# Weight merges of a feed-forward on four 32-row parts of TensorE, four weight rows each, instead of two 64-row parts with eight

**Trace summary.** The page is one execution under the profiler, slowest core; times in us unless marked ns, Lnnn a source line. Parts: engine busy times, 40 slices in busy tenths (PEclk is TensorE's granted clock), DMA queues, the critical chain, the costliest instruction groups (busy, mean ns, idle before and its releaser), DMA issues. The chain is left out here.

```text
span 1276.6 us, 33231 instructions
## 1 busy us (share of the span) xinstructions
PE 1180.1 (92%) x12565; PEld 852.2 (67%) x12565; DVE 963.9 (76%) x1677; ACT 674.7 (53%) x1497; POOL 587.9 (46%) x835
## 2 busy tenths in 40 slices
PE   4798899999999999589999999999999996998994
PEld 4575688778778778356666666666676664754662
DVE  7778656765765775878888888888888885776776
ACT  5854122123113113267788778877877775332673
POOL 1426888888888000543333333333333320815674
PEclk9998899999999999779999999999999999889997
DMA  8605444545545110785656566656666620434661
GB/s 219 160 1 187 123 145 137 173 137 145 168 136 164 47 37 1 113 146 95 96 92 96 98 99 99 99 99 99 99 98 99 97 40 2 116 116 143 196 183 43
DMA packets 111754, 141.82 MB, mean 111 GB/s; under 512 B 10317, under 2 KB 94776, under 8 KB 109380
## 3 DMA queue, kind: packets, MB, share of 16 engines
q1 hardware_dynamic: 97796, 96.15, 37.2%
q0 software_dynamic: 13824, 43.84, 12.0%
HBM read 105.79 MB, written 30.49 MB: 107 GB/s over the span
## 5 line engine op out<-in xcount | busy, mean ns | idle before, releaser
L1269 DVE TENSOR_REDUCE s_neg_max<-banks 112x3 bf16<-112x1461 f32 (+1 forms) x192 | 290.2, 1512 | 44.8 <-PE banks L1385 44.7
L1183 ACT ACTIVATE s_prob<-banks 128x448 f32<-128x448 f32 x512 | 272.8, 545 | 91.1 <-PE banks L1411 76.3
L714 DVE TENSOR_TENSOR s_m<-banks,s_base 128x512 f32<-128x512 f32 x256 | 161.2, 683 | 100.6 <-PE banks L868 100.3
L1411 PE MATMUL banks<-s_q_t,s_k_t 112*128 112x112 bf16 x2048 | 186.5, 215 | 1.1 <-ACT s_prob L1183 1.0
L1411 PEld LDWEIGHTS banks<-s_q_t,s_k_t 112*128 112x128 bf16 x2048 | 124.1, 98 | 72.6 <-issue 50.6
L868 PE MATMUL banks<-s_gate_sel,s_tw 64*128 64x256 f32 x1024 | 132.5, 399 | 1.3 <-DVE s_m L714 1.3
L911 PE MATMUL banks<-s_m,s_act_t 128*112 128x256 f32 x512 | 128.2, 388 | 1.5
L1427 PE MATMUL banks<-s_prob,s_v 128*32 128x112 f32 (+1 forms) x4096 | 125.8, 263 | 0.7 <-ACT s_prob L1183 0.7
L893 PEld LDWEIGHTS banks<-s_x_t,s_m 128*128 128x128 f32 x1024 | 116.7, 192 | 10.6 <-issue 7.6
L893 PE MATMUL banks<-s_x_t,s_m 128*128 128x112 f32 x1024 | 122.4, 278 | 0.0
L808 ACT ACT_TABLE_LOAD x8 | 10.3, 1283 | 206.5 <-PE banks L893 206.5
(11 more groups left out here) (312 smaller groups left out, 2209.7 us busy)
## 6 DMA issues: line engine op xcount, KB each, us to landing
k_parts<-s_k_split POOLq DMA_DIRECT2D x64, 281.2 KB, 3.6
s_k_t<-k_parts SPq DMA_DIRECT2D x32, 562.5 KB, 8.0
s_tw<-in_tw SPq DMA_DIRECT2D x16, 1024.0 KB, 5.3
s_k_raw<-in_ctx_k POOLq DMA_DIRECT2D x64, 187.5 KB, 3.7
s_k_t<-k_parts SPq DMA_DIRECT2D x32, 375.0 KB, 5.3
s_v_raw<-in_ctx SPq DMA_DIRECT2D x32, 256.0 KB
s_src<-in_ctx SPq DMA_DIRECT2D x8, 896.0 KB, 15.6
s_k_t<-k_parts SPq DMA_DIRECT2D x32, 187.5 KB, 9.0
```

Of the source, the lines that this page charges most:

```text
L714: nc.vector.tensor_tensor(dst[:, :, :, rows_], got, base[:, :, rows_].unsqueeze(2).broadcast_to([P, 2, B, HR]), ALU.add).then_inc(S["merge ...
L1183: nc.scalar.activation(prob[t % 2][:, c, :], w.bank(SCORE + n % SRING, P, TILE), ACT.Exp, scale=DH ** -0.5).then_inc(S["exp_done"], 1)
L1269: nc.vector.tensor_reduce(neg_max[half][:, ROWS + first:ROWS + end, 0], w.banks[0:T, MAX:MAX + end - first, 0:NKEY], AX.X, ALU.max, negate ...
L1411: last = nc.tensor.matmul(w.bank(SCORE + n % SRING)[:, s * T:(s + 1) * T], k_t[k][0:ROWS_MAX, h, c * P:(c + 1) * P], q_t[k][0:ROWS_MAX, h, :],
```

**Timings so far.**

- median of 3 runs: 1276.74 us (1276.67 to 1284.18)
- the profiled execution's own time: 1278.38 us
- its span: 1276.6 us
- feed-forward merges, first to last (line 868): 140.2 to 498.0 us
- 225 to 270 us: PE, PEld, DVE, ACT, POOL busy: 44.85, 35.57, 30.78, 8.88, 38.42 us
- granted TensorE clock, 225 to 270 us: 1.00
- line 868 (merges), PE: x1024, 399 ns of one, 132.5 us busy
- line 893 (hidden products), PE: x1024, 278 ns of one, 122.4 us busy
- line 911 (output products), PE: x512, 388 ns of one, 128.2 us busy
- line 714 (evacuation of merges), DVE: x256, 683 ns of one, 161.2 us busy
- merges' starts in the first half of a chunk: 398.49, 404.17, 409.85 us
- merges' starts in the second half: 415.71, 421.58, 427.44, 433.24 us

**Reference program.**

```python
h = jax.nn.relu(jnp.einsum('bsh,oh->bso', x, gate_w1) + gate_b1)
g = (jnp.einsum('bso,eo->bse', h, gate_w2) + gate_b2).mean(axis=1)
mW1 = W1 + jnp.einsum('be,efh->bfh', g, TW1)      # a merged matrix for each batch
mb1 = b1 + g @ Tb1
mW2 = W2 + jnp.einsum('be,ehf->bhf', g, TW2)
mb2 = b2 + g @ Tb2
u = jax.nn.gelu(jnp.einsum('bsh,bfh->bsf', x, mW1) + mb1[:, None, :])
out = jnp.einsum('bsf,bhf->bsh', u, mW2) + mb2[:, None, :]
```

**Change tried.** Each merge matmul takes 32 of the 128 partitions, four weight rows and 32 x 4 = 128 columns. Two units are one: 16 matmuls where there were 8, each quarter into its own bank, and all four banks 0 to 3 are used each time (the first chunk's merges for `m1` alternate between banks 0-3 and 4-7, and start after the bias has been split). TensorE waits for the last evacuation of the pair of units before. VectorE still evacuates 512 columns in one operation, four for two units. The rows of the inputs are laid out to match.

```diff
-                def merge_unit(n, rows_):
-                    pe.wait_ge(S["merged"], nth(2 * (n[0] - 2) + 1))
-                    for m in range(2):
-                        for half in range(2):
-                            tile = slice(half * HALF, (half + 1) * HALF)
-                            last = nc.tensor.matmul(w.bank(2 * (n[1] % 2) + half)[:, m * B * HR:(m + 1) * B * HR],
-                                                    rows_(m)[tile], sel[tile], start=True, stop=True)
+                def merge1(c, v, first=False):
+                    bank = 4 * (v % 2) if first else 0
+                    if v == 0:
+                        pe.wait_ge(tw1_in, 32 * (c + 1))
+                    pe.wait_ge(S["merged"], nth(4 * (V * c + v - (2 if first else 1)) + 3))
+                    for s in range(2):
+                        for m in range(KD):
+                            for q in range(4):
+                                tile = slice(q * QUARTER, (q + 1) * QUARTER)
+                                got = w.bank(bank + q).rearrange("p (m b s r) -> p m b s r", m=KD, b=B, s=2)
+                                last = nc.tensor.matmul(got[:, m, :, s, :], tw1[tile, 2 * v + s, m * P:(m + 1) * P],
+                                                        sel[tile], start=True, stop=True)
                     last.then_inc(S["merge_ps"], 1)
...
+                def merge2(c, v):
+                    if v == 0:
                         pe.wait_ge(tw2_in, 32 * (c + 1))
+                    pe.wait_ge(S["merged"], nth(4 * (V * c + V1 + v - 1) + 3))
+                    for s in range(2):
+                        for m in range(2):
+                            for q in range(4):
+                                tile = slice(q * QUARTER, (q + 1) * QUARTER)
+                                got = w.bank(q).rearrange("p (b m s r) -> p b m s r", b=B, m=2, s=2)
+                                last = nc.tensor.matmul(got[:, :, m, s, :], tw2[tile, 4 * v + 2 * s + m, :],
+                                                        sel[tile], start=True, stop=True)
+                    last.then_inc(S["merge_ps"], 1)
...
-                    if first:
-                        pe.wait_ge(S["bias2_done"], 1)
...
+                pe.wait_ge(S["bias2_done"], 1)
+                for v in range(V1):
+                    merge1(0, v, True)
```

On VectorE:

```diff
+                def merged1(c, v, q, bank=0):
+                    if v == 0 and q == 0:
                         dve.wait_ge(tw1_in, 32 * (c + 1))
+                    dve.wait_ge(S["merge_ps"], nth(V * c + v))
+                    cols = slice(2 * v * ER + 2 * q * QR, 2 * v * ER + 2 * (q + 1) * QR)
+                    nc.vector.tensor_tensor(m1[:, :, :, cols],
+                                            w.bank(bank + q).rearrange("p (m b r) -> p m b r", m=2, b=B),
+                                            base1[:, :, cols].unsqueeze(2).broadcast_to([P, 2, B, 2 * QR]),
+                                            ALU.add).then_inc(S["merged"], 1)
...
+                    nc.vector.tensor_tensor(m2[:, :, cols], w.bank(q).rearrange("p (b r) -> p b r", b=B),
+                                            base2[:, cols].unsqueeze(1).broadcast_to([P, B, 4 * QR]),
+                                            ALU.add).then_inc(S["merged"], 1)
...
-                    for p in range(0, PAIRS, 4):
-                        merged1(c + 1, p // 2)
-                        added(c, p)
-                        added(c, p + 1)
-                        merged1(c + 1, p // 2 + 1)
-                        added(c, p + 2)
-                        added(c, p + 3)
+                    for v in range(V1):
+                        merged1(c + 1, v, 0)
+                        merged1(c + 1, v, 1)
+                        added(c, 4 * v)
+                        merged1(c + 1, v, 2)
+                        added(c, 4 * v + 1)
+                        merged1(c + 1, v, 3)
+                        added(c, 4 * v + 2)
+                        added(c, 4 * v + 3)
```

More of the change, by code:

```diff
@@ L181, in gate_inputs @@
               "gate2_rep_t": sb("gate2_rep", [P, KD, P]), "gate2_b": sb("gate2_b", [E, 1]),
-              "gate2_rep_b": sb("gate2_rep_b", [P, 1]), "same_row": sb("same_row", [P, ER // 2]),
+              "gate2_rep_b": sb("gate2_rep_b", [P, 1]), "same_row": sb("same_row", [P, ER // 4]),
               "tb1": sb("tb1", [E + 1, F]), "tb2": sb("tb2", [E + 1, D])}
@@ L561, in stage2 @@
     U = U1 + U2
-    HR, HALF = ER // 2, P // 2
+    QR, QUARTER = ER // 4, P // 4
+    V1, V2 = U1 // 2, U2 // 2
+    V = V1 + V2
     PAIRS = B // 2
@@ L576, in stage2 @@
         gate_1 = sb("s2_gate_1", [E + 1, B])
-        gate_sel = sb("s2_gate_sel", [P, B, HR])
+        gate_sel = sb("s2_gate_sel", [P, B, QR])
         bias1 = sb("s2_bias1", [P, FC, B, 1])
@@ L688, in _ @@
                 dve.wait_ge(S["gate_done"], 2)
-                nc.vector.tensor_tensor(gate_sel[:], gate_er[:].unsqueeze(2).broadcast_to([P, B, HR]),
-                                        same_row[:].unsqueeze(1).broadcast_to([P, B, HR]), ALU.mult).then_inc(S["sel_done"], 1)
+                nc.vector.tensor_tensor(gate_sel[:], gate_er[:].unsqueeze(2).broadcast_to([P, B, QR]),
+                                        same_row[:].unsqueeze(1).broadcast_to([P, B, QR]), ALU.mult).then_inc(S["sel_done"], 1)
                 dve.wait_ge(S["bias1_ps"], 1)
@@ L706, in _ @@
                 split_bias()
-                def merged_unit(n, dst, base):
-                    dve.wait_ge(S["merge_ps"], nth(n[0]))
-                    for half in range(2):
[L712 to L716, removed]
@@ L718, in merged1 @@
-                def merged1(c, u):
-                    if u == 0:
-                        dve.wait_ge(tw1_in, 32 * (c + 1))
[L721 to L725, removed]
-                        dve.wait_ge(tw2_in, 32 * (c + 1))
-                    cols = slice(2 * u * ER, 2 * (u + 1) * ER)
-                    merged_unit((U * c + U1 + u, u), m2[:, :, cols].rearrange("p b (m r) -> p m b r", m=2),
-                                base2[:, cols].rearrange("p (m r) -> p m r", m=2))
+                def merged1(c, v, q, bank=0):
+                    if v == 0 and q == 0:
+                        dve.wait_ge(tw1_in, 32 * (c + 1))
+                    dve.wait_ge(S["merge_ps"], nth(V * c + v))
[4 more added lines that the diff above has]
+                                            ALU.add).then_inc(S["merged"], 1)
@@ new lines, in merged2 @@
+                def merged2(c, v, q):
+                    if v == 0 and q == 0:
+                        dve.wait_ge(tw2_in, 32 * (c + 1))
+                    dve.wait_ge(S["merge_ps"], nth(V * c + V1 + v))
+                    cols = slice(4 * v * ER + 4 * q * QR, 4 * v * ER + 4 * (q + 1) * QR)
+                    nc.vector.tensor_tensor(m2[:, :, cols], w.bank(q).rearrange("p (b r) -> p b r", b=B),
+                                            base2[:, cols].unsqueeze(1).broadcast_to([P, B, 4 * QR]),
+                                            ALU.add).then_inc(S["merged"], 1)
@@ L738, in chunk @@
                 def chunk(c):
-                    for u in range(U2):
-                        merged2(c, u)
-                    for p in range(0, PAIRS, 4):
-                        merged1(c + 1, p // 2)
-                        added(c, p)
-                        added(c, p + 1)
-                        merged1(c + 1, p // 2 + 1)
-                        added(c, p + 2)
-                        added(c, p + 3)
+                    for v in range(V2):
+                        for q in range(4):
+                            merged2(c, v, q)
+                    for v in range(V1):
[7 more added lines that the diff above has]
+                        added(c, 4 * v + 3)
                 def last_chunk(c):
-                    for u in range(U2):
-                        merged2(c, u)
+                    for v in range(V2):
+                        for q in range(4):
+                            merged2(c, v, q)
                     for p in range(PAIRS):
@@ L761, in early_statistics @@
                     nc.vector.bn_aggr(w.mean_var[:, b, :], stats[:, b, :])
-                for u in range(U1):
-                    merged1(0, u)
+                for v in range(V1):
+                    for q in range(4):
+                        merged1(0, v, q, 4 * (v % 2))
                 chain.loop(FC - 1, 0, chunk)
@@ L860, in _ @@
                 sel = gate_sel[:].rearrange("p b r -> p (b r)")
-                def merge_unit(n, rows_):
-                    pe.wait_ge(S["merged"], nth(2 * (n[0] - 2) + 1))
-                    for m in range(2):
-                        for half in range(2):
-                            tile = slice(half * HALF, (half + 1) * HALF)
-                            last = nc.tensor.matmul(w.bank(2 * (n[1] % 2) + half)[:, m * B * HR:(m + 1) * B * HR],
```

(42 more changed lines are left out.)

**Predicted.** It took TensorE to set the time where the change acts (busy 44.85 of every 45 us in the feed-forward). Savings of 29 + 6 - 2 = 33 us made 1244 us likeliest, 8 in 10 between 1234 and 1260.

**Effect.** Change in run time: -2.4%.

The changed kernel takes 1247 us where the one before took 1277: ratio 0.9756, 95% interval 0.9722 to 0.9790. Its profiled execution took 1247.64 us, with a span of 1245.8 us. Some executions of several kernels took 50 to 65 us longer at a lower granted clock (one of the changed kernel's four, 1309 us; the median of the other three is 1246.45 us), and the ratios, the intervals and the times of the experiments leave them out where a kernel has others.

The account below looks back on a forecast made before the run.

Parts of the forecast that it names:

- The merge would take 1.1 us: Feed-forward merges: the 32 records of a pair of units take about 1.1 us, 0.9 less than before.
- 32-row matmuls start together: Merge, from the attention: row parts with banks of their own run abreast, taking 0.41 us in all, as one alone.
- 0.13 us a record: Merge: pace of 128-column records on each part, eight in a row, from the hidden products' 0.12 us for 112 columns.
- First half: First half of each chunk: 0.9 us saved per pair of units, 8 chunks x 4 pairs, 29 us.
- one set of banks costs nothing: First half: VectorE's four evacuations (2.6 us) fit behind 3.83 us of hidden products, so waiting for all four banks is free.
- Second half: Second half of a chunk: VectorE's 5.6 us limits the quarter, 5.87 falling to about 5.65 us; 7 x 4 x 0.2 = 6 us.
- the closer coupling of merge and evacuation: Second half: with one set of banks, merge and evacuation follow each other more closely; quarter about 5.65 us.
- The later first merges: Start of the feed-forward: first merges wait until the bias is split, starting about 2 us later.
- The slower ending: Merges: the four parts' weight loads pass singly at 0.10 us, 3.2 us a pair, 1.2 more in 60 pairs, about 1350 us.
- 29 + 6 - 2 = 33: Whole kernel: first-half gain plus second-half gain minus the later start, 33 us saved.

**Why the prediction held, and where its terms were off.**

The main cause of the 30 us is that the four 32-row parts of TensorE work on merges at the same time. The merge of two units fell from 2.00 to 1.17 us; with the sixteen matmuls sent out one part after the other, and nothing else changed, it took 2.82 us and the feed-forward ended 104 us later. Everything else in the change costs: with matmuls left on two 64-row parts but the new grouping (one wait for two units, one set of banks, VectorE's new order, a later start), the kernel took 1295 us, 18 to 20 more than before. So the parts bring 48 us, and 18 of them are given back (1277 + 18 - 48 = 1247). The prediction had the gain and most of its places right; the size of the merge and the second half came close by workings that the runs don't bear out.

- **The merge would take 1.1 us.** Right: 1.17 us, and 1.10 from its start to the next instruction's. The reasoning was sound in its first half (32-row matmuls start together) but not in its second, which took each part to run at 0.13 us a record with the four sharing nothing. One part alone runs at 0.086 us a record (2.75 us for 32), two in turn at 0.052, four at 0.034: a gain of 2.5 times, not 4, from a faster base. Two errors met in the right number, which was luck. The page "TensorE: Matmul & The Clock Gate" of the Trainium skill, in "Measured speedup vs the span model", gives 3.07 times for four row tiles at 512 columns; the 2.5 times here, with 128 columns and a weight load for every matmul, are less.
- **First half: 8 x 4 x 0.9 = 29 us, and one set of banks costs nothing.** The mechanism was right: VectorE has emptied the banks 1.1 us before TensorE wants them. The period, from one merge to the next, fell by 0.82 us, 31 times: 25.5 us. The thirty-second is in the first chunk's start.
- **Second half: VectorE's work of 5.6 us leaves 0.2 us of the 0.9 a quarter, 6 us.** The amount was close (0.32 us in 24 quarters and 0.66 in the first chunk's four: 10 us), the reason was not what the runs show. A ring of hand-overs sets the 5.54 us: merge, two evacuations, an addition, a third evacuation, an addition, the last output products, next merge. With 0.5 us of VectorE's work taken from the third evacuation the period fell to 5.15 us and the kernel to 1235 us; with as much taken from the fourth, which isn't on the ring, it stayed at 5.54 us, and the kernel took 1246 us. Nor is the shorter merge lost in the ring, as it is itself a step of it: with the new grouping, merges of 1.10, 1.65, 1.93 and 2.75 us (to the next instruction) gave periods of 5.54, 6.08, 6.34 to 6.41 and 7.16 us, so the saving arrives in full. What takes most of it away is the new grouping, which made the time from the output products' start to the next merge 4.4 us where it was 3.93, as the last two pairs of outputs now wait 0.57 and 0.55 us for an addition, where their loads had gaps of 0.46 and 0.16 us. The prediction named the closer coupling of merge and evacuation, but sized the quarter by VectorE's sum, and gave the new order no price. The Trainium skill's page "TensorEngine Tiling (Array Packing)" says in "PSUM Bottleneck" that tiling speeds up TensorE but not the evacuation. The trace agrees as far as one evacuation goes: 683 ns before and after, with the merge at 1.17 us instead of 2.00.
- **The later first merges cost 2 us.** Undersized in the profiled execution: from the gates to the second merge of the first chunk 27.25 us instead of 22.95, 4.3 more. VectorE, which sets the pace there with sixteen evacuations (9.7 us), starts them 10.4 us after the gates instead of 6.3, and TensorE's first hidden products take 5.06 us instead of 3.83 at a granted clock of 0.85 (158 to 175 us). With the first merge sent out ahead of the wait, the stretch was 22.6 us. Two other executions with the changed kernel's start needed 25.1 and 23.5 us, 2.2 and 0.6 more than before, so 2 us lies within the scatter.
- **The slower ending: loads one at a time, 3.2 us a merge.** It did not come. Thirty-two loads took 0.98 us, 0.03 each, where a 64-row load had 0.10.

The sum: 25.5 + 9.9 - 4.3 = 31.1 us from the gates to the last output products, against 29 + 6 - 2 = 33. The gates themselves came 1.2 us later in this execution, so the last output products begin 29.9 us earlier (502.0 to 472.1). The span is 30.8 us shorter; the other 0.9 us arise after the feed-forward.

**What to carry to other kernels.**

Matmuls with few rows of contraction gained from row parts here only with neighbours in the instruction order on different parts (each part had a bank of its own in every run); in part order the same matmuls were 2.4 times slower (2.82 to 1.17 us). Before sizing such a gain, lay out the period of each stage as a ring of starts through both engines, with the new order and the new waits in it: here the shorter merge came off both periods in full, but the regrouping that goes with it added 0.5 us where output products wait for VectorE's additions, and nothing where they don't. Price that regrouping by itself; here it cost 18 to 20 us, and with two parts in turn it ate all of the gain (1280 us).

**What the runs showed of the hardware.**

- A 32-row float32 record with 128 columns and a 32 x 128 load follows the last one on the same part after 0.086 us, while the hidden products (128 rows, 112 columns) need 0.12 us a record. The one with fewer rows and more columns was the faster, which I had not expected; they differ in more than the rows, and what makes the difference isn't shown.
- Merges with one, two and four parts in turn took 2.75, 1.65 and 1.10 us to the next instruction. The gain flattens: the second part saves 1.10 us, the next two 0.55 together.
- Scattered output into PSUM (each matmul writes runs of 4 elements, where it wrote 256 in a row) did not show in VectorE's reading, which goes over the whole bank as before: 683 ns for an evacuation before and after.
